# Attention and experts on one core: each engine's order laid anew, x kept on chip, K stored in parts

## The diff under test

SP, POOL, PE, ACT and DVE all get a new written-out order inside a batch. With it:

- all 16 batches of x are loaded in the opening: eight into xin, eight into the last columns of w13 (xin2), whose pieces 14 and 15 then wait for the norm1 of those batches; ACT issues four of the loads. add_res reads xin for batches 0 to 7, and load_res loads x again only for 8 to 15.
- the K parts are stored once each (kparts_d); load_k reads them with repeats, in three DMAs. Batch 0's rows are copied from kp straight into kst (first_k).
- the query buffers are cleared one by one (clear_q), with q_residual2 between.
- the casts of two constants move from DVE to ACT.
- scatter is cut into two halves and stands in the odd batch, behind root_unit, with add_res between the halves; slot gets a third buffer.
- neg_transpose and copy_negT come behind the fourth product and exponential instead of the second and third, neg_split's first step comes at the end of the batch before; q_transpose, q_part1 and q_part2 work one batch further ahead (i + 5, in the second half of the batch).
- 7 pieces of split_lo instead of 8 are POOL's; the order of the others changes, and the last batch and the tail hold more of them.

```diff
--- before.py
+++ after.py
...
+K_RUNS = [(0, 3), (3, 2), (5, 1)]
...
+        xin2 = w13[:, 1, E * KC * F - XR * D:].rearrange("p (b d) -> p b d", b=XR)
...
-                if b >= XR:
-                    sp.wait_ge(norm1, b - XR + 1)
-                sp.dma_start(xin[:, b % XR, :], x[b * P:(b + 1) * P, :]).then_inc(in_x[b % XR], 16)
-
-            def store_k(j, steps, first, n):
-                sp.wait_ge(k_split, steps)
-                sp.dma_start(kstack_d[first:first + n].rearrange("i p n -> p i n"),
-                             kp[:, j, None, :].broadcast_to((P, n, KV * P))).then_inc(kstack_out, 16)
+                sp.dma_start(held_x(b), x[b * P:(b + 1) * P, :]).then_inc(in_x[b], 16)
+
+            def first_k(j):
+                if j == 0:
+                    sp.wait_ge(const_b, 2)
+                sp.wait_ge(k_split, (1, 3, 4)[j])
+                first, n = K_RUNS[j]
+                for t in range(first, first + n):
+                    sp.dma_start(kst[t * HD:(t + 1) * HD, 0, :], kp[0:HD, j, :]).then_inc(kst_in[0], 16)
+
+            def store_k(j):
+                sp.dma_start(kparts_d[j], kp[:, j, :]).then_inc(kparts_out, 16)
...
             def load_k(b):
-                if b == 0:
-                    sp.wait_ge(kstack_out, 48)
-                    sp.wait_ge(const_b, 2)
+                if b == 1:
+                    sp.wait_ge(kparts_out, 48)
                 if b >= KR:
                     sp.wait_ge(e_ready, 8 * (b - KR + 1))
-                sp.dma_start(kst[0:QK_ROWS, b % KR, :],
-                             kstack_d[:, b * HD:(b + 1) * HD, :]).then_inc(kst_in[b % KR], 16)
+                for j, (first, n) in enumerate(K_RUNS):
+                    sp.dma_start(kst[first * HD:(first + n) * HD, b % KR, :],
+                                 kparts_d[j, None, b * HD:(b + 1) * HD, :].broadcast_to((n, HD, KV * P)))\
+                        .then_inc(kst_in[b % KR], 16)
...
+                if b < QR:
+                    sp.wait_ge(q_zero, 2 * b + 2)
...
+                if n >= 2 * W_PIECES - 2:
+                    sp.wait_ge(norm1, B - 4 * (2 * W_PIECES - 1 - n))
...
+            load_x(0)
+            load_x(1)
+            load_x(2)
+            load_x(3)
+            first_k(0)
+            store_k(0)
+            load_x(8)
+            load_x(9)
+            first_k(1)
+            first_k(2)
             write_q(0)
-            load_x(XR)
...
+            store_k(1)
+            store_k(2)
+            load_x(11)
+            load_x(10)
+            stack_q(0)
+            write_q(1)
+            load_k(1)
+            write_q(2)
+            stack_q(1)
...
+                if 8 <= i < B:
+                    load_res(i)
+                if 3 <= i + 4 < B:
+                    write_q(i + 4)
+                if i == 9:
+                    load_w2(4)
+                if i == 5:
+                    load_w2(1)
+                if 2 <= i + 3 < B:
                     stack_q(i + 3)
-                if 0 <= i + 3 < B:
-                    load_k(i + 3)
+                if 0 <= i + 1 < B:
+                    lay_neg(i + 1)
...
+                if 0 <= i - 1 < B:
+                    store_x2(i - 1)
                 if 0 <= i + 1 < B:
                     load_v(i + 1)
-                if 0 <= i + 1 < B:
-                    lay_neg(i + 1)
-                if 0 <= i < B:
-                    load_res(i)
...
-                if i + 4 < B:
-                    write_q(i + 4)
-                if i % 2 == 1 and 3 <= i < B:
+                if i % 2 == 1 and 0 <= i - 3 < B - 2:
                     copy_rows((i - 3) // 2)
...
+                if 2 <= i + 4 < B:
+                    load_k(i + 4)
...
+            def clear_q(r, after):
+                if after:
+                    pool.wait_ge(q_last, after)
+                part = slice(r * H * P // 2, (r + 1) * H * P // 2)
+                pool.memset(qst_raw[STRIP:2 * STRIP, part], 0.0).then_inc(q_zero, 1)
+                pool.wait_ge(q_zero, 2 * r + 1)
+                pool.memset(qst_raw[2 * STRIP:P, part], 0.0).then_inc(q_zero, 1)
+                pool.wait_ge(q_zero, 2 * r + 2)
...
-            def scatter(p):
+            def scatter(p, u):
                 lo, hi = UNITS[p]
-                pool.wait_ge(pos_step, POS * (p + 1))
-                pool.wait_ge(row_copied[p % 3], 16 * (p // 3 + 1))
-                pool.wait_ge(w_step, 3 * (p + 1))
-                pool.wait_ge(tok_put, p + 1)
-                for n in range((hi - lo) * TOPK):
+                if u == 0:
+                    pool.wait_ge(pos_step, POS * (p + 1))
+                    pool.wait_ge(row_copied[p % 3], 16 * (p // 3 + 1))
+                    pool.wait_ge(w_step, 3 * (p + 1))
+                    pool.wait_ge(tok_put, p + 1)
+                for k in range(TOPK):
+                    n = TOPK * u + k
                     pool.indirect_dma_start(
-                        slots_d, IndirectOffsetOnAxis(ap=slot[:, p % 2, n:n + 1], axis=0),
-                        rows[:, lo % 4 + n // TOPK, n % TOPK, :], None).then_inc(rows_out[p % 2], 16)
+                        slots_d, IndirectOffsetOnAxis(ap=slot[:, p % 3, n:n + 1], axis=0),
+                        rows[:, lo % 4 + u, k, :], None).then_inc(rows_out[p % 2], 16)
...
+            clear_q(0, 0)
+            clear_q(1, 0)
             q_residual2(0)
+            clear_q(2, 1)
             q_residual2(1)
+            clear_q(3, 2)
+            clear_small()
+            q_residual2(2)
             root_rows(2)
...
+                if 3 <= i + 4 < B:
+                    q_residual2(i + 4)
+                if i % 2 == 1 and 0 <= i - 3 < B - 2:
                     root_unit((i - 3) // 2)
+                if i == 6:
+                    split_lo(3)
+                if i % 2 == 1 and 0 <= i - 3 < B - 2:
                     put_tokens((i - 3) // 2)
...
-                if i % 2 == 0 and i >= 4:
+                if i % 2 == 1 and 0 <= i - 5 < B - 2:
+                    scatter((i - 5) // 2, 0)
+                if i % 2 == 0 and 0 <= i - 4 < B - 2:
                     add_seen((i - 4) // 2)
                 if 0 <= i - 1 < B:
                     add_res(i - 1)
-                if i % 2 == 0 and i >= 4:
-                    scatter((i - 4) // 2)
...
+                if i == 15:
+                    split_lo(7)
+                if i % 2 == 1 and 0 <= i - 5 < B - 2:
+                    scatter((i - 5) // 2, 1)
...
+                if 0 <= i - 1 < B:
+                    pv(i - 1, 1)
...
+                if 8 * i + 18 < KV * B:
+                    score_group(8 * i + 18)
+                if i >= 0:
+                    e_products(i, 3)
+                if 8 * i + 19 < KV * B:
+                    score_group(8 * i + 19)
+                if 0 <= i + 1 < B:
+                    neg_transpose(i + 1, max(2, min(i + 4, B - 1)), min(i, B - 1), (i - 5) // 2)
+                if i >= 0:
+                    e_products(i, 4)
...
+                if 8 * i + 20 < KV * B:
+                    score_group(8 * i + 20)
+                if i >= 0:
+                    e_products(i, 5)
+                if 3 <= i + 5 < B:
+                    q_transpose(i + 5, max(2, min(i + 4, B - 1)), min(i + 1, B - 1), (i - 5) // 2)
+                if 8 * i + 21 < KV * B:
+                    score_group(8 * i + 21)
+                if 0 <= i < B:
+                    pv(i, 0)
+                if i >= 0:
+                    e_products(i, 6)
...
+            load_x(4)
+            load_x(5)
+            load_x(6)
+            k_part(0)
+            load_x(7)
             normal1(0)
+            k_part(1)
             q_part1(0)
             q_part2(0)
+            cast_constants()
...
+                if i >= 0:
+                    exps(i, 2)
+                if 0 <= i - 1 < B:
+                    copy_oT(i - 1)
+                if i >= 0:
+                    exps(i, 3)
+                if 0 <= i + 1 < B:
+                    copy_negT(i + 1)
+                if i == 15:
+                    split_hi(9)
+                if i >= 0:
+                    exps(i, 4)
+                if i % 2 == 1 and 0 <= i - 3 < B - 2:
+                    normal2(i - 3)
+                if i >= 0:
+                    exps(i, 5)
+                if i % 2 == 0 and 0 <= i - 4 < B - 2:
+                    weight_exp((i - 4) // 2)
+                if i % 2 == 1 and 0 <= i - 3 < B - 2:
+                    normal2(i - 2)
...
+            split_hi(12)
+            copy_oT(15)
+            split_hi(13)
+            split_hi(14)
+            normal2(14)
+            weight_exp(6)
+            split_hi(15)
...
+            split_hi(24)
+            copy_x2T(7)
+            normal2(15)
+            weight_exp(7)
+            split_hi(25)
+            split_hi(26)
+            split_hi(27)
+            split_hi(28)
+            split_hi(29)
+            copy_x2T(8)
+            split_hi(30)
+            split_hi(31)
+            weight_exp(8)
...
+            root_first(0)
```

(55 more changed lines are left out.)

560 lines of the change are left out of this document (311 added, 249 removed).

## The program it belongs to

```python
x = x + _L0_xattn_ref(_layernorm(x), ctx_512, ctx_512)      # x (16, 128, 256), ctx (16, 128, 64)
x = x + _L0_ffn_ref(_layernorm(x), gate_w, w1, w2, w3)
# attention: 32 query heads of width 8, 8 key/value heads, 4 query heads to each
scores = jnp.einsum('bkgsd,bktd->bkgst', qh, kh) / scale
out = jnp.einsum('bkgst,bktd->bkgsd', jax.nn.softmax(scores, axis=-1), vh)
# experts: 8, of which each token takes the 2 with the highest probability
scores = jnp.einsum('ti,ei->te', xt, gate_w)
expert_weights, expert_indices = jax.lax.top_k(jax.nn.softmax(scores, axis=-1), 2)
x1 = jax.nn.silu(jnp.einsum('ti,eoi->teo', xt, w1))
x3 = jnp.einsum('ti,eoi->teo', xt, w3)
expert_outs_all = jnp.einsum('teo,eio->tei', x1 * x3, w2)   # weighted sum over the two chosen
```

## The kernel as it stood

| | us |
|---|---|
| median of 3 runs (lowest to highest) | 503.43 (502.18 to 504.77) |
| the profiled execution | 502.8 |
| its span, first to last instruction | 501.0 |
| PE busy | 378.0 |
| DVE busy | 247.6 |
| ACT busy | 195.4 |
| POOL busy | 177.0 |

### One profiled run, no edit

One profiled execution on the slowest core, in us unless ns is written; L12 is line 12 of the kernel. 1 busy time (PEld: TensorE's weight loads), 2 busy tenths in 40 slices (PEclk: granted clock), 3 DMA queues, 4 the chain that ended last, 5 costly groups with the idle time before them and its releaser, 6 DMA issues.

```text
span 501.0 us, 8509 instructions
## 1 busy us (share of the span) xinstructions
PE 378.0 (75%) x2233; PEld 264.8 (53%) x2256; DVE 247.6 (49%) x718; ACT 195.4 (39%) x395; POOL 177.0 (35%) x298
## 2 busy tenths in 40 slices
PE   0155968677868586859351499999999999999990
PEld 0033434334544343433131378888888888888870
DVE  7757848574848485845268532323223232332320
ACT  3213748445646555556544123232232322323220
POOL 9330025065443425261754013232232323323231
PEclk9998979895969988975855599999999999999996
DMA  6465777886785777421115122323333232332311
GB/s 208 112 108 116 180 181 194 207 211 173 199 215 171 207 183 216 107 86 33 69 50 179 42 43 43 54 53 53 53 44 55 48 53 53 51 54 43 43 21 21
DMA packets 47598, 52.99 MB, mean 106 GB/s; under 512 B 18640, under 2 KB 40272, under 8 KB 47568
## 3 DMA queue, kind: packets, MB, share of 16 engines
q1 hardware_dynamic: 39264, 42.00, 32.4%
q0 software_dynamic: 7152, 9.34, 11.8%
q10 hardware_dynamic: 1152, 1.29, 0.8%
HBM read 32.66 MB, written 17.47 MB: 100 GB/s over the span
## 4 chain that ended last, share of the span: by engine, by line
PE 55%; DVE 13%; POOL 9%; issue 8%; DMA 8%; ACT 3%; SPq 1%; ACTq 0%; another core or an unknown queue 0%; POOLq 0%; DVEq 0%
PE bank L716 22%; PE bank L734 13%; POOL slots_d L436 5%; DMA qst<-negT 5%; PE bank L726 3%; PE bank L597 3%; PE bank L584 3%; PE bank L630 2%; DVE wlo L1065 2%; PE bank L561 2%; PE bank L704 2%; DVE negm L994 2%; PE bank L558 1%; DVE identb L1111 1%; DVE stat L939 1%
## 5 line engine op out<-in xcount | busy, mean ns | idle before, releaser
L524 POOL DMA_INDIRECT out_rows<-ys,meta x39 | 60.6, 1555 | 159.6 <-DVE ys L1247 157.1
L994 DVE TENSOR_REDUCE negm<-bank 128x4 f32<-128x512 f32 x128 | 84.6, 680 | 53.3 <-PE bank L561 52.1
L775 ACT ACTIVATE prob<-bank 128x512 f32<-128x512 f32 x128 | 75.9, 597 | 64.3 <-PE bank L584 45.2
L1240 DVE TENSOR_TENSOR gat<-bank,sil 128x512 f32<-128x512 f32 x39 | 27.0, 692 | 112.5 <-PE bank L716 112.5
L734 PE MATMUL bank<-w,gT 128*128 x312 | 73.9, 380 | 0.8 <-ACT gT L917 0.8
L584 PE MATMUL bank<-qst,kst 128*128 128x512 bf16 x106 | 46.3, 442 | 32.4 <-ACT prob L775 25.4
L911 ACT ACTIVATE sil<-bank 128x512 f32<-128x512 f32 x39 | 23.3, 599 | 105.8 <-PE bank L716 105.8
L716 PE MATMUL bank<-whi,xhi 128*128 x156 | 60.3, 468 | 1.2 <-ACT xhi L905 1.2
L734 PEld LDWEIGHTS bank<-w,gT 128*128 128x128 f32 x312 | 56.3, 190 | 7.1 <-issue 1.0
L561 PEld LDWEIGHTS bank<-kst,qst 125*128 125x128 bf16 x512 | 43.9, 107 | 30.0 <-issue 10.5
L561 PE MATMUL bank<-kst,qst 125*128 125x128 bf16 x512 | 54.5, 236 | 0.3
(11 more groups left out here) (119 smaller groups left out, 515.9 us busy)
## 6 DMA issues: line engine op xcount, KB each, us to landing
xs<-slots_d SPq DMA_DIRECT2D x39, 129.0 KB, 2.0
w<-in_w1T SPq DMA_DIRECT2D x8, 512.0 KB, 6.6
w<-in_w3T SPq DMA_DIRECT2D x8, 512.0 KB, 6.7
...
```

The costliest lines, as they stand in the source:

```text
L524: pool.indirect_dma_start(out, IndirectOffsetOnAxis(ap=meta[:, r4, 0:1].bitcast(I32), axis=0), ys[:, r4, :], None, compute_op=ALU.add).the ...
L775: act.activation(prob[:, k, :], ps_e[k % 2][:, :], ACT.Exp, scale=SCALE).then_inc(exp_done, 1)
L994: dve.tensor_reduce(negm[:, b % 2, g * G:(g + 1) * G], ps_s[(8 * b + g) % 3][:, :].rearrange("p (h t) -> p h t", h=G), AX.X, ALU.max, nega ...
L1240: dve.tensor_tensor(gat[:, u, :], ps_h3[u][:, :], sil, ALU.mult).then_inc(g_done, 1)
```

## Measured

Run time went down by 7.7%.

The median went from 502.81 us (4 runs, 498.77 to 504.77) to 464.27 us (4 runs, 461.52 to 465.07); the ratio is 0.9233 with a 95% interval of [0.9163, 0.9304]. 475.0 was forecast, with 458 to 492 as the range. The profiled execution took 464.91 us, its span 463.0.

A forecast was written before the change was run, and what follows sets the result against it. Waits ahead of the expert tiles were taken as the bound, chiefly normal2 behind POOL's scatters and PE for negT. From 502.8 us, -7.5 - 14.3 - 7.9 + 1.4 gives 474.5, forecast as a 475 us median, range 458 to 492.

The forecast's parts named there:

- What bounds it, and the stall: Ahead of the tiles engines wait; in odd batches normal2 waits for root_unit behind four scatters, 29.4 us in 6 waits.
- Opening, -7.5: Up to the first exponential: smaller clears, earlier stack_q and K straight to kst bring it from 46.07 to 38.5 us.
- Batches 0 to 11, -14.3: Stage of 153.50 us: root_unit stalls go, negT loop and DMA queue remain; 11.6 us a batch, 139.2 in all.
- the negT loop: In each batch: first product to copy_negT, SP's issue, DMA landing, next product; 10.9 us a batch, 131 for 12.
- SP no longer stands in stack_q ahead of lay_neg: SP's order in batches 0 to 11: stack_q's data were written a batch ago, so no wait there; no separate size.
- Batches 12 to 15, -7.9: Last four batches: stalls of 5.27 and 5.85 us go, splits enter batch 15; 43 us for 50.85, bounds -11 and -2.
- Tail, +1.4: Behind the last exponential: more splits ahead of copy_x2T(7), dst after 18.8 us instead of 17.4; bounds -2 and +4.
- K, nothing: K stored once, read in three DMAs a batch: 0.7 us more SP issuing, off the path, so no time.
- A: Rival: DMA queues bind, batches 0 to 11 keep 147 to 153 us, kernel 484 to 490; chance 0.12.
- C: Rival: negT lands late in the batches; at 8.3 us landing other gains are used up, at 9 512 us; chance 0.08.
- D: Rival: the wait only moves, add_res or q_residual2 behind half scatters holding batches as long; 497 us, chance 0.05.
- B: Rival: everything overlaps, batches 0 to 11 take 124.5 us and the last four 40; kernel 457 us, chance 0.09.

The follow-up runs named there:

- the control: The changed kernel run again without any edit, as the mark for runs on the same chip: 463.64 us, ratio 0.922 to the kernel before.
- a_w2_late: The changed kernel with w2's eight pieces loaded in batches 8 to 15 instead of 4 to 11: 464.29 us, ratio 0.921 to the kernel before.
- a_write_late: The changed kernel with write_q issued a batch later, right ahead of the stack_q that reads it back: 484.49 us, ratio 0.968 to the kernel before.
- b_scatter_odd: The kernel before with only POOL's four scatters of a unit moved into the odd batch, behind root_unit and add_res: 483.90 us, ratio 0.959.
- a_tail: The changed kernel with POOL's and ACT's splits and last residual steps reordered behind the last batch: 461.21 us, ratio 0.916 to the kernel before.
- a_kq: The changed kernel with query buffers cleared whole again and K's parts stored six times, read in one transfer: 462.10 us, ratio 0.916 to the kernel before.

## Afterwards

### Why the prediction was right, and where it was off

**What bounds it, and the stall: right.** normal2 stood for root_unit behind four scatters, and moving them is worth 20.7 us alone and 32.3 when undone. The sign was carried by this step.

**Opening, -7.5: -7.4, in part by two misses that cancel.** stack_q(0) was issued at 16.5 us (16.1 forecast), the first scores started at 22.1 (22.3). Batch 1's stack went at 25.6, not 23.6, and its first product at 31.6, not 29.8: some of it for DVE's three- and four-column tensor_scalars beside POOL's new memsets (the one at 13.13 beside q_residual2, a tensor operation),

```profile
12.34 0.16 DVE L1143 TENSOR_SCALAR rs<-mv 128x3 f32<-128x3 f32 x1
...
13.13 0.58 DVE L1171 TENSOR_SCALAR rs<-rs 128x3 f32<-128x3 f32 x1
14.53 1.04 DVE L1171 TENSOR_SCALAR rs<-rs 128x3 f32<-128x3 f32 x1
...
20.86 0.98 DVE L1143 TENSOR_SCALAR rs<-mv 128x4 f32<-128x4 f32 x1
...
21.87 1.83 DVE L1145 TENSOR_SCALAR rs<-rs 128x4 int32<-128x4 int32 x1
```

which take 0.16 to 0.17 with POOL idle. root_first(1) ended at 16.2, not 15.0. negT then landed in 3.2 us where 4.9 was taken, and that gave the time back. On the Trainium skill (SBUF — State Buffer, Who interferes with whom): the rule that was weighed there, up to 3.5 us, holds in this trace, and cost root_first(1) 0.4 and 0.9 us.

**Batches 0 to 11, -14.3: -20.6 (-22.4 in the control). The mechanism was right, the term mis-sized.** I took 11.6 us a batch, above the 10.9 of the negT loop, for a collision of loop and DMA queue. Measured: 11.1 and 10.9 us a batch. The loop's own estimate was the answer to within 0.2 us, and what was added for the queue came to next to nothing: a_w2_late took load out of the batches and they stayed as long. In the mean only, though: three batches do not end in the loop, and a granted clock of 0.72, of which the sum has no term, made one of them 12.0 us long. The step "SP no longer stands in stack_q ahead of lay_neg" had no price of its own in my sum. It has one: taking it back costs 17 us in these batches, 23 in all (a_write_late). And the scatters' 18.3 us of stall would have given 5.9 without it, since the negT loop was the next thing late (b_scatter_odd).

**Batches 12 to 15, -7.9 with a lowest bound of -11: -13.7 (-16.3 in the control), outside the bound.** The step that failed is the bound: I let the two stalls (11.1 us) be the most that could go. The granted clock came on top, which stood at 0.79 in this stage and 0.50 behind a stall: with the scatters moved alone it was 0.95, PE's busy time for the same products 29.6 us for 35.2, and 12.1 us went. In the two profiles of the changed kernel PE's busy time was 33.3 us at 0.86 and 27.4 at 1.00. The clock should have been in the bound as 35.17 x (1 - 0.79), some 7 us of PE time, of which what lies on the path counts.

**Tail, +1.4 with an upper bound of +4: +6.7 (+7.5), outside the bound.** dst came 24.1 us behind the last exponential, not 18.8. My walk through DVE's order has no term for POOL's work: root_unit(7) behind a split and the scatters on POOL, ACT's wait for it and the ten split_hi behind that wait, and then add_res(15) behind another split, put the last residual at 220.97. a_tail, which takes these orders apart, gets 2.7 to 3.5 us of it back. The rest was not recovered: two attempts lost on POOL's splits what they won in order.

**K, nothing: shown** (a_kq, 131.3 against 131.1 us). The Trainium skill's rule on an outermost broadcast (DMA: Bandwidth & Descriptors, Rules for kernel authors) makes no time here; whether fewer engines carried those transfers no run here shows. **Tiles, nothing:** -3.0 (-2.1). Here the term that failed is "the moved wait in add_out", put at nothing: 2.4 us go behind the landing of the last add_out. The kernel before waits for that landing (494.7 us) and only then starts POOL's closing drain, 5.9 us, to 500.8. The changed kernel waits for an add only ahead of the next one, so the drain starts beside the last add (455.1) and ends 3.6 us after its landing at 459.2. Both profiles of the changed kernel show it, and b_scatter_odd, which keeps the old wait, does not. The first tile was 0.6 us shorter in one profile and 0.2 longer in the other.

**Of the rivals,** A fell (a share of 0.81, and a_w2_late). C's mechanism is what now ends nine of twelve batches, but below its price: 5.7 us from issue to use, at most 7.3, not 8.3. D fell but for one batch: in batch 6 SP's write_q did stand for POOL's q_residual2, and negT went out 1.8 us late. B's 457 lies nearer than my 475, though its 124.5 us for batches 0 to 11 were not reached: the last four batches, taken at 40, were quicker by the clock. Of what the forecast said one would see, the first exponential came at 38.6 us, L978's two waits in the batches were 1.12 us each ("under 1"), and the granted clock was 0.90 in batches 5 to 13 ("over 0.9"). Odd and even batches were not alike: from batch 2 to 11 the odd ones took 11.0 us in the mean and the even ones 12.1 (10.5 and 12.3 in the control), where before the odd ones were the long ones. "Wrong if PE waits for negT in most batches (C)" and "the tail is much over 33 us" were named as signs of being wrong, and both were there; that the time lay inside the range all the same is in part luck, the gain of the batches being larger than forecast and the tail's loss too.
